# First attention: the softmax probabilities computed with keys on the partitions from a second score product

## What was changed

A fourth part of 8 elements is added to every head: in the queries it holds the negative maximum divided by 32768, split into two float16 numbers, and in the keys it holds 32768 twice. The first product uses the first three parts (24 rows) and feeds only the maximum. The queries with the maximum in them are stacked a second time, and a second product with the operands exchanged puts the shifted scores in PSUM with keys on the partitions. ScalarE takes the exponential from there. The transposes of the probabilities, the subtraction on VectorE and the float32 eviction on ScalarE are gone. The two sequences of a tile now sit on the two halves of the partitions in the values; each head gets its own products in the weighing, and the output is transposed and projected by sequence. The rearranging of `wv` on GpSimd is gone, and some work on VectorE, ScalarE and GpSimd is in another order.

```diff
+HOT = 3 * HD0
-OW = 2 * 2 * (HD0 + 1)
+OW = 2 * (HD0 + 1)
+SHIFT = 32768.0
 # TensorE
             def project_values(t, slot):
-                for b in range(2):
-                    for hp in range(2):
-                        mm = pe.matmul(b_vo[hp * SEQ:(hp + 1) * SEQ, b * P:(b + 1) * P], cT[:, b * SEQ:(b + 1) * SEQ],
-                                       wv[:, hp, :], start=True, stop=True)
+                pe.matmul(b_vo[:, 0:D], xcT[:, slot, KD * P:KD * P + P], wv[:, :], start=True, stop=True).then_inc(s["v_done"], 1)
+            def stack_shifted(t, slot, h):
+                n = 2 * t + h + 1
+                have(pe, s["shift_set"], n)
+                have(pe, s["exp_done"], n - 1)
+                for g in range(GL):
+                    a = HH * h + 4 * g
+                    mm = pe.transpose(b_r[:, g * (P // 2):(g + 1) * (P // 2)].bitcast(F16), halves[:, slot, 0, a:a + 4, :, :], id16[:, :])
+                mm.then_inc(s["again_done"], 1)
+            def scores(h, rows):
+                for j in rows:
+                    for g in range(GL):
+                        for b in range(2):
+                            at = (GL * j + g) * SEQ
+                            seq = slice(b * SEQ, (b + 1) * SEQ)
+                            mm = pe.matmul(b_s[seq, at:at + SEQ], qst[h][32 * j:32 * j + HOT, g, seq],
+                                           kst[h][32 * j:32 * j + HOT, g, seq], start=True, stop=True)
+            def shifted_scores(h, rows):
+                for j in rows:
+                    for g in range(GL):
+                        for b in range(2):
...
+                            mm = pe.matmul(b_r[seq, at:at + SEQ], kst[h][32 * j:32 * j + 32, g, seq],
+                                           shq[h][32 * j:32 * j + 32, g, seq], start=True, stop=True)
+            def both_scores(t, h, t_r, h_r):
...
+                    scores(h, (0, 2)).then_inc(s["s_front"], 1)
+                    shifted_scores(h_r, (1, 3)).then_inc(s["r_front"], 1)
+                    have(pe, s["s_front"], n)
+                    scores(h, (1, 3)).then_inc(s["s_done"], 1)
+                    have(pe, s["r_front"], m)
+                    shifted_scores(h_r, (0, 2)).then_inc(s["r_done"], 1)
-            def transpose_probs(t, h):
-                for i in range(PAIRS):
-                    mm = pe.transpose(b_pT[:, i * P:(i + 1) * P], prob[:, h, 2 * i:2 * i + 2, :], ident[:, :])
             def weigh_values(t, slot, h):
-                    for n, (a, b) in enumerate(((0, 0), (0, 1), (1, 0))):
-                        mm = pe.matmul(b_o[:, i * OW:(i + 1) * OW], probT[:, h, a, i, :], vbd[:, slot, b, h * PAIRS + i, :, :, :],
-                                       start=(n == 0), stop=(n == 2))
+                    for e in range(2):
+                        a = 2 * i + e
+                        f = GL * (a % 4) + a // 4
+                        for n, (x, y) in enumerate(((0, 0), (0, 1), (1, 0))):
+                            mm = pe.matmul(b_o[e * SEQ:(e + 1) * SEQ, i * OW:(i + 1) * OW], probT[:, h, x, f * SEQ:(f + 1) * SEQ],
+                                           vbd[:, slot, y, HH * h + a, :, :], start=(n == 0), stop=(n == 2))
             def project_output(t):
-                for h in range(HALVES):
-                    mm = pe.matmul(b_vo[:, D:2 * D], attnT[:, h, :], wout[:, h, :], start=(h == 0), stop=(h == HALVES - 1))
+                for e in range(2):
+                    for b in range(2):
+                        mm = pe.matmul(b_vo[b * SEQ:(b + 1) * SEQ, D:2 * D], attnT[:, b, e * SEQ:(e + 1) * SEQ], wout[:, e, :],
+                                       start=(e == 0), stop=(e == 1))
             def even(t, slot):
                 stack_heads(t, slot, 0)
                 transpose_inputs(t + 2, slot)
-                    scores(t, 0)
+                both_scores(t, 0, t - 1, 1)
                 transpose_output(t - 3, 1 - slot)
                 weigh_values(t - 2, slot, 1)
                 project_output(t - 3)
-                    transpose_probs(t - 1, 1)
             def odd(t, slot):
+                    stack_shifted(t, slot, 0)
                     stack_heads(t, slot, 1)
                     project_values(t, slot)
-                    scores(t, 1)
+                both_scores(t, 1, t, 0)
+                    weigh_values(t - 1, 1 - slot, 0)
                     project_heads(t + 2, slot)
-                    weigh_values(t - 1, 1 - slot, 0)
-                    transpose_probs(t, 0)
+                    stack_shifted(t, slot, 1)
 # ScalarE
+            def copy_shifted(t, h):
+                act.copy(shq[h][:, :, :].rearrange("p g n -> p (g n)"), b_r[:, 0:BANK // 2].bitcast(F16)).then_inc(s["again_used"], 1)
             def exponent(t, h):
-                act.activation(prob[:, h, :, :], prob[:, h, :, :], ACT.Exp, ...)
+                act.activation(probT_f[:, h, :], b_r[:, :], ACT.Exp, ...)
-            def whole_probs(t, h):
-                act.copy(probT_f[:, h, :], b_pT[:, :]).then_inc(s["pT_whole"], 1)
             def high_probs(t, h):
-                act.copy(probT[:, h, 0, :, :], b_pT[:, :].rearrange("p (i n) -> p i n", i=PAIRS)).then_inc(s["pT_high"], 1)
+                act.copy(probT[:, h, 0, :], probT_f[:, h, :]).then_inc(s["p_high"], 1)
 # VectorE
-            def shift_scores(t, h):
-                dve.tensor_reduce(mx[:, h, :], sc, AX.X, ALU.max).then_inc(s["max_done"], 1)
-                dve.tensor_tensor(prob[:, h, :, :], sc, mx[:, h, :].unsqueeze(2).broadcast_to([P, HH, SEQ]), ALU.subtract).then_inc(s["sub_done"], 1)
+            def find_maximum(t, slot, h):
+                dve.tensor_reduce(mx[:, h, :].rearrange("p (g j) -> p j g", g=GL), b_s[:, :].rearrange("p (j g k) -> p j g k", g=GL, k=SEQ), AX.X, ALU.max).then_inc(s["max_done"], 1)
+                dve.tensor_scalar(high, top, -1.0 / SHIFT, None, ALU.mult).then_inc(s["shift_high"], 1)
+                dve.scalar_tensor_tensor(out=low, in0=top, scalar=-1.0 / SHIFT, in1=high, op0=ALU.mult, op1=ALU.subtract).then_inc(s["shift_set"], 1)
             def divide(t, slot, h):
-                for b in range(2):
-                    last = dve.reciprocal(rden[rows, h, :, :], ov[rows, :, b, :, HD0])
+                dve.reciprocal(rden[:, h, :, :], ov[:, :, :, HD0]).then_inc(s["rden_done"], 1)
-                for b in range(2):
-                    last = dve.tensor_tensor(attn[rows, slot, h, :, :, :], ov[rows, :, b, :, 0:HD0], ...)
+                dve.tensor_tensor(attn[:, slot, :, h, :, :].rearrange("p b i d -> p i b d"), ov[:, :, :, 0:HD0], ...)
```

More of the change, by code:

```diff
@@ L92, in attention0 @@
         wk = sb("a_wk", [P, D])
-        wv_raw = sb("a_wv_raw", [P, D])
-        wv = sb("a_wv", [P, 2, D // 2])
-        wout = sb("a_wout", [P, HALVES, D])
+        wv = sb("a_wv", [P, D])
+        wout = sb("a_wout", [P, 2, D])
         bout = sb("a_bout", [P, D])
@@ L112, in attention0 @@
         qst = [sb(f"a_q{h}", [P, GL, P], F16) for h in range(HALVES)]
+        shq = [sb(f"a_shq{h}", [P, GL, P], F16) for h in range(HALVES)]
         kst = [sb(f"a_k{h}", [P, GL, P], F16) for h in range(HALVES)]
         mx = sb("a_mx", [P, HALVES, HH])
[L115 to L118, removed]
+        probT_f = sb("a_probT_f", [P, HALVES, HH * SEQ])
@@ L119, in attention0 @@
+        probT = sb("a_probT", [P, HALVES, 2, HH * SEQ], F16)
+        vbd = sb("a_vbd", [P, 2, 2, HALVES * HH, 2, HD0 + 1], F16)
         id16 = sb("a_id16", [P, P], F16)
         rden = sb("a_rden", [P, HALVES, PAIRS, 2])
-        attn = sb("a_attn", [P, 2, HALVES, PAIRS, 2, HD0])
-        attnT = sb("a_attnT", [P, HALVES, P])
+        attn = sb("a_attn", [P, 2, 2, HALVES, PAIRS, HD0])
+        attnT = sb("a_attnT", [P, 2, P])
         b_xT, b_qk, b_vo, b_o = ps("b_xT"), ps("b_qk"), ps("b_vo"), ps("b_o")
@@ L140, in rotated, with shift_of_heads @@
         def rotated(slot, qk):
-            pattern = ("p h (r c) d -> p r h c d", "p h (c r) d -> p r h c d")[qk]
-            parts = halves[:, slot, qk, :, :, :].rearrange(pattern, r=2)
-            return rot[:, qk * H0:(qk + 1) * H0, :].unsqueeze(2).broadcast_to([P, H0, 2, HD0]), parts[:, 0], parts[:, 1]
+            parts = halves[:, slot, qk, :, :, :]
+            whole = rot[:, qk * H0:(qk + 1) * H0, :]
+            high = (parts[:, :, 0:2, :], parts[:, :, 0:3:2, :])[qk]
+            low = parts[:, :, 2 - qk, :]
+            return whole, high, parts[:, :, 0, :], low
         parts_of_heads = [[rotated(slot, qk) for qk in range(2)] for slot in range(2)]
+        def shift_of_heads(slot, h, part):
+            return halves[:, slot, 0, HH * h:HH * (h + 1), 3, part]
         AHEAD, BEHIND = 3, 3
@@ L170, in _ @@
             sp.dma_start(bout[:, :], io["L0_xattn_bout"].partition_broadcast(P)).then_inc(s["wv_in"], 16)
-            for p4 in range(2):
-                for p2 in range(2):
-                    for p0 in range(2):
-                        for hp in range(2):
[L176 to L179, removed]
```

(144 more changed lines are left out.)

52 lines of the change are left out of this document (19 added, 33 removed).

## What the kernel has to compute

```python
x = x + _L0_xattn_ref(_layernorm(x, axis=-1), ctx_1024, pos, pos, Wq, Wkv, Wout, bout)
# inside:
q = apply_axial_rope((x @ Wq).reshape(b, n, 32, 8), pos_map)
k = apply_axial_rope(k.reshape(b, ctx_n, 32, 8), ctx_pos_map)      # k, v = split(ctx @ Wkv)
logits = jnp.einsum('bqhd,bkhd->bhqk', q, k) * (1 / sqrt(8))
w = jax.nn.softmax(logits, axis=-1)
attn = jnp.einsum('bhqk,bkhd->bqhd', w, v).reshape(b, n, 256)
return attn @ Wout + bout
```

## Baseline

| | before |
|---|---|
| median of 3 runs | 1826.91 us (1822.87 to 1828.31) |
| profiled execution, its own time | 1822.66 us |
| its span in the profile | 1820.8 us |
| TensorE matmul busy over the span | 1660.9 us (91%) |
| VectorE busy | 1283.0 us (70%) |
| ScalarE busy | 1065.9 us (59%) |
| GpSimd busy | 522.3 us (29%) |
| mean granted TensorE clock | 0.971 |
| stretch 100 to 360 us (inside the first attention): TensorE / VectorE / ScalarE / GpSimd busy | 215.9 / 245.0 / 201.6 / 183.4 of 260 us |

### One profiled run, no edit

How to read it: one execution, slowest core, us unless ns; L and a number is a source line. 1 busy time by engine, 2 the same in 40 slices (tenths; PEclk the granted TensorE clock), 3 DMA queues, 4 the chain that set the end, 5 groups by cost and what they waited for, 6 DMA issues and landing times. The chain is left out here.

```text
span 1820.8 us, 43782 instructions
## 1 busy us (share of the span) xinstructions
PE 1660.9 (91%) x15290; PEld 1365.5 (75%) x15290; DVE 1283.0 (70%) x2638; ACT 1065.9 (59%) x2303; POOL 522.3 (29%) x501
## 2 busy tenths in 40 slices
PE   4788888887899999869999999999999999989998
PEld 3666666665688888748888888888888888868665
DVE  5999999995634443467877778787778787766333
ACT  3677777774322322357777777777777777656222
POOL 2666776672300000011111111111111111116566
PEclk9899999997899999989999999999999999999999
DMA  5000000001300000050000000000000000013442
GB/s 170 6 7 6 4 6 6 6 2 51 139 1 0 0 0 0 7 169 16 14 9 14 14 14 14 14 7 14 14 14 14 14 7 15 7 36 136 139 120 81
DMA packets 68030, 59.69 MB, mean 33 GB/s; under 512 B 16762, under 2 KB 63998, under 8 KB 67328
## 3 DMA queue, kind: packets, MB, share of 16 engines
q1 hardware_dynamic: 62688, 46.26, 8.9%
q0 software_dynamic: 5280, 12.61, 2.1%
HBM read 42.03 MB, written 18.65 MB: 33 GB/s over the span
## 5 line engine op out<-in xcount | busy, mean ns | idle before, releaser
L1439 POOL TENSOR_TENSOR c_pn<-c_prob,c_rden 128x256 f32<-128x256 f32 x128 | 78.6, 614 | 644.6 <-DVE c_rden L1385 644.6
L1256 PE MATMUL c_b_out<-c_wm,c_pc 128*128 128x256 f32 x1536 | 215.5, 289 | 0.1
L1364 DVE TENSOR_REDUCE c_ssq<-c_sq 128x4 f32<-128x512 f32 x256 | 169.5, 680 | 52.6 <-ACT c_sq L1295 42.8
L1206 PE MATMUL c_b_q<-c_wq,c_xT 128*128 128x512 f32 x768 | 202.6, 399 | 0.0
L1256 PEld LDWEIGHTS c_b_out<-c_wm,c_pc 128*128 128x128 f32 x1536 | 189.9, 188 | 11.8 <-issue 0.2
L1206 PEld LDWEIGHTS c_b_q<-c_wq,c_xT 128*128 128x128 f32 x768 | 146.0, 190 | 35.6
L1308 ACT ACTIVATE c_qkT<-c_b_t,c_gain 128x512 f32<-128x512 f32 x128 | 88.0, 688 | 107.7 <-PE c_b_t L1217 107.7
L841 ACT ACTIVATE b_sg<-b_gate 128x512 f32<-128x512 f32 x64 | 38.3, 598 | 191.4 <-PE b_gate L779 191.2
L616 POOL TENSOR_TENSOR a_probT<-a_probT_f,a_probT 128x1024 f16<-128x1024 f32 x64 | 136.6, 2135 | 11.7 <-ACT a_probT L396 11.7
L1217 PE MATMUL c_b_t<-ident_sb,c_qk 128*128 128x128 f32 x1024 | 133.8, 273 | 5.7 <-DVE c_qk L1369 5.6
L1382 DVE TENSOR_REDUCE c_den<-c_prob 128x4 f32<-128x256 f32 x128 | 53.8, 420 | 102.1 <-ACT c_prob L1316 102.1
(11 more groups left out here) (289 smaller groups left out, 4262.5 us busy)
## 6 DMA issues: line engine op xcount, KB each, us to landing
expert_rows_in<-blank_row SPq DMA_DIRECT2D x39, 128.5 KB, 2.7
d_ring<-expert_rows_in SPq DMA_DIRECT2D x39, 128.5 KB, 2.3
x_sb<-in_x SPq DMA_DIRECT2D x4, 1024.0 KB, 8.8
c_ctx_k<-in_ctx SPq DMA_DIRECT2D x64, 64.0 KB, 2.3
token_base<-x_sb SPq DMA_DIRECT2D x8, 512.0 KB, 3.0
a_ctx<-in_ctx SPq DMA_DIRECT2D x32, 64.0 KB, 1.8
next_weights<-in_L_xattn_Wo SPq DMA_DIRECT2D x1, 2048.0 KB, 8.5
next_weights<-in_L_xattn_Wq SPq DMA_DIRECT2D x1, 2048.0 KB, 12.8
```

What stands on the lines that cost most here:

```text
L1206: mm = pe.matmul(b_q[:, :], xT[a][:, k * P:(k + 1) * P], wq[b][:, k, cols], start=(m == 0), stop=(m == 3 * KD - 1))
L1256: mm = pe.matmul(b_out[:, 0:D], pc[a][:, ch.c % 2, h, :], wm[b][:, ch.c * CH + h, :], start=(ch.c == 0 and h == 0 and m == 0), stop=(ch.c ...
L1364: dve.tensor_reduce(ssq[:, i * CH:(i + 1) * CH], sq[:, i, :].rearrange("p (h d) -> p h d", d=HD1), AX.X, ALU.add).then_inc(s["ssq_done"], 1)
L1439: pool.tensor_tensor(pn[:, :, :], prob[:, ch.c % 2, :, :], rden[:, :].unsqueeze(2).broadcast_to([P, CH, SEQ]), ALU.mult).then_inc(s["pn_do ...
```

## Forecast, written ahead of the run

VectorE was taken to bound the kernel before, TensorE after: 9.9 - 2.1 + 1.5 + 0.5 + 0.8 + 0.3 = 10.9 us, plus 0.3 waiting, 11.2 us a tile. Saving 0.55 us on 32 tiles, less 3 us, gave 1812 us, range 1784 to 1844.

## Measured

New time over old: 1.0232, so slower.

| | before | after |
|---|---|---|
| median | 1825.86 us (4 runs) | 1868.85 us (1863.24 to 1871.58, 4 runs) |
| ratio, 95% interval | | 1.0232 [1.0203, 1.0262] |
| span of the profiled execution | 1820.8 us | 1868.4 us |
| TensorE / VectorE / ScalarE / GpSimd busy | 1660.9 / 1283.0 / 1065.9 / 522.3 us | 1691.7 / 1293.4 / 1052.7 / 490.7 us |
| mean granted TensorE clock | 0.971 | 0.929 |

The change made the kernel slower by 43 us. Where the time went can be read from one instruction that every half of every tile has once, the maximum over the keys. The first fence is the view of that source line of the kernel before, the second the same of the changed kernel.

The account below looks back on a forecast made before the run.

Parts of the forecast that it names:

- VectorE bounded the kernel before: Kernel before, where the change acts: VectorE is the limit, busy 11.58 of 12 us.
- 11.75 us a tile: Kernel before: time of a tile, from 16 VectorE subtractions in 94 us, two to a tile.
- Four tiny instructions come back, perhaps 0.7 us: VectorE, each tile: four tiny instructions are added, perhaps 0.7 us, against 2.45 us of subtractions and about 1 us lost.
- the 8.8 forecast: VectorE's work on a tile after the change: it falls to about 8.8 us.
- TensorE takes over as the limit: After the change TensorE sets the pace of a tile, at 11.2 us.
- 0.3 us of waiting: TensorE, each tile: some 0.3 us of waiting for the copies between stacking and scores, added to 10.9 us of work.
- The second score product: TensorE, scores: two more sets of scores add 1.5 us a tile.
- The weighing: TensorE, weighing the values: 48 half-size products instead of 24, about 1.1 us a half, 0.8 us more a tile.
- the output projection: TensorE, projecting the output: twice the products on half the weight columns, 0.3 us more than 1.13 us.
- Less 3 us for a longer pipeline: Whole kernel: 3 us taken off the gain of about 18 us because the pipeline gets longer.
- The strongest way to slower: TensorE: small products cost as much as large ones, 12.6 us a tile, about 1854 us; slower by over 0.3% had 0.21.

## Review

### Why the prediction was wrong

The prediction was 1812 us, 15 us faster than before; measured were 1868.85 us, 43 us slower. The main cause: the change puts two VectorE instructions on 16 elements between the maximum and the second stacking (of the queries with the maximum in them), and they are held up by GpSimd instructions that run beside them. The second took 2.07 us as a median instead of 0.23 us, and TensorE, the copies and the next scores waited for it. With GpSimd's subtraction only made to wait until the shift was written, no instruction changed, the kernel took 1788.69 us. With the maximum copied to PSUM and read there, the kernel took 1781.35 us, though GpSimd ran beside the tiny instructions as before. With GpSimd's subtraction cut to an eighth, the second tiny instruction fell to a median of 0.38 us and the kernel took 1786.06 us (one run). The hold-up thus costs 80 to 88 us, and the rest of the change is worth 39 to 43 us.

Point by point:

- That VectorE bounded the kernel before, at 11.6 of 12 us, holds (245.0 of 260 us in 100 to 360 us). Its 11.75 us a tile for the kernel before were read a little short, from 16 subtractions in 94 us: by the 43 maxima in 260 us it was 12.1 us.
- "Four tiny instructions come back, perhaps 0.7 us": this step failed. In 200 to 304 us of the changed kernel a half paid 1753 + 545 ns for its two, 4.6 us a tile. VectorE went to 11.9 us a tile instead of the 8.8 forecast. Without the hold-up it is 213.12 / 25 = 8.5 us with the maximum in PSUM and 219.07 / 25 = 8.8 us with GpSimd's subtraction delayed. The size of an instruction gave its price when alone, not beside GpSimd. That VectorE's sum then comes out near 8.8 is in part luck: with the maximum in PSUM the three tiny instructions of a half take 0.64 us, 1.3 us a tile, and the rest of VectorE's work is 7.2 us instead of 8.1. Some 0.6 us of the difference is the normalising of the next point, which was held up in the kernel before and no longer is; the prediction did not count it.
- A sign of the hold-up stood in the trace of before and was not asked for. The normalising of a tile reads and writes only SBUF; in the kernel before (first fence, 200 to 294 us) it took 992 ns in the mean, in the changed kernel (second fence, 200 to 304 us), where it was moved in the order, 397 ns for the same 256 elements. The third fence is the kernel before: the normalising starts inside GpSimd's subtraction, which ends at 208.66 us, and ends at 208.81 us.

```profile
L489 DVE TENSOR_SCALAR a_xln<-x_sb,mv,rstd 128x256 f32 x8 | 7.9, 992 | 0.0
```

```profile
L518 DVE TENSOR_SCALAR a_xln<-x_sb,mv,rstd 128x256 f32 x8 | 3.2, 397 | 0.0
```

```profile
206.53 2.13 POOL L616 TENSOR_TENSOR a_probT<-a_probT_f,a_probT 128x1024 f16<-128x1024 f32 x1
...
207.77 1.04 DVE L489 TENSOR_SCALAR a_xln<-x_sb,mv,rstd 128x256 f32 x1
```

- "TensorE takes over as the limit", with 10.9 us of work and 0.3 us of waiting, 11.2 us a tile. In the changed kernel it waited for the shift instead, 1.9 us a tile in 100 to 360 us; that it was busy 208.98 / 19.5 = 10.7 us a tile, close to the forecast, is luck, at a granted clock of 0.82. Without the hold-up it is the busiest engine, but the sizes were wrong. With the maximum in PSUM a tile takes 260 / 25 = 10.4 us and TensorE is busy 230.44 / 25 = 9.2 us of it, so 1.2 us are waiting and not 0.3; 22.9 us of the stretch, 0.9 us a tile, are waits for ScalarE's copy of the queries ahead of the scores. The second score product was put at 1.5 us a tile; 64 mixed products take 0.94 us where 32 took 0.79, so it costs 0.3 us. Made one set after the other they took 1.38 us a half, and the kernel 1824.69 us, as much as before: without the mixing the whole gain is lost. The weighing takes 0.94 us a half instead of 0.77, so 0.35 us a tile and not 0.8, and the output projection 1.07 us instead of 1.13, so nothing and not 0.3. (By the prediction's own pace, 0.79 us for 32, 48 weighing products would take 1.2 us; it wrote 1.1, but its 0.8 us a tile go with 1.2.)
- "Less 3 us for a longer pipeline" was too little. From 12.1 to 10.4 us on each of 32 tiles would be 54 us; the kernel with the maximum in PSUM gained 43.
- The strongest way to slower, "small products cost as much as large ones" with TensorE at 12.6 us a tile, gave a time 15 us from the measured one, but it isn't what happened: in the changed kernel 48 weighing products took 0.94 us and not 1.54, and the output projection 1.07 us and not 2.26.
- The granted clock fell from 0.96 to 0.82 in 100 to 360 us. It is a consequence: with the hold-up gone it is 0.95 to 0.98 with the same products. And it did not set the pace. In a stretch at 0.96 (200 to 214 us) two second stackings of the changed kernel with the same place in the order lie 13.44 us apart, the mean of the longer stretch at 0.82 being 13.3:

```profile
200.13 0.61 PE L263 MATMUL b_r<-a_id,a_halves 128*128 128x128 f16 x4
...
213.57 0.40 PE L263 MATMUL b_r<-a_id,a_halves 128*128 128x128 f16 x4 [1.65 <-DVE a_halves L549]
```

### What to carry to other kernels

The size of a small instruction gives its price only where nothing holds it up: here 0.23 us became 2.07 us beside a GpSimd instruction. Before adding a small VectorE instruction to a loop of dependences, look at what GpSimd runs at that moment and where the operands lie, and compare shortest and median duration of the same instruction in the trace. If they differ much, order the two with a wait, or take an operand from PSUM; here both turned a loss of 43 us into a gain of 39 to 43. Check in the new timeline that the wait moved the instruction: a first try that waited for a shift written long before changed nothing (1870.91 us). Two sets of small products that use different rows of the array were best issued mixed here, 0.94 against 1.38 us a half.

### What the runs showed of the hardware

- A VectorE instruction with two SBUF inputs that starts 0.14 us after a GpSimd subtraction of SBUF tensors ends just behind it, whether that takes 0.43 or 2.13 us; with one of the inputs in PSUM it takes 0.23 us beside the same subtraction. The maximum, which reads PSUM, never changed (1212 to 1228 ns). The Trainium skill, "SBUF — State Buffer", section "Who interferes with whom", states that a VectorE instruction with two SBUF inputs contends with a GpSimd instruction that reads SBUF, and that one with at most one SBUF input outside the two-port modes does not; the traces agree, with 2.07 us against 0.23 us with one of the two in PSUM.
- A VectorE instruction with one SBUF input and an SBUF output is held up as well: 0.68 us beside the GpSimd instruction of 1.30 us, ending 0.06 us behind it, and in one half of the changed kernel 2.06 us beside the long one, where the second tiny instruction then ran free in 0.23 us:

```profile
184.15 2.13 POOL L633 TENSOR_TENSOR a_probT<-a_probT_f,a_probT 128x1024 f16<-128x1024 f32 x1
184.28 2.06 DVE L547 TENSOR_SCALAR a_halves<-a_mx 128x16 f16<-128x16 f32 x1
186.37 0.23 DVE L549 SCALAR_TENSOR_TENSOR a_halves<-a_mx,a_halves 128x16 f16<-128x16 f32 x1
```

With its input in PSUM the same instruction took 0.23 us in all 64 halves. The same section of the Trainium skill states that `tensor_scalar` can enter a two-port mode and can then contend, if its operands meet that mode's conditions; the 2.06 us agree.

- 64 score products of 64 columns in two sets took 0.94 us mixed over different groups of rows and 1.38 us one set after the other, both at a granted clock of 1.00 around the products that were timed (200 to 204 us of the one kernel, 205 to 208 us of the other). The Trainium skill, "TensorEngine Tiling (Array Packing)", section "Key Properties", states that different tiles of the array can load weights and multiply in parallel; the runs agree as far as they go: they do not separate that from the filling of the waits between the first and the second part of a set.
